# A block-causal row-maximum pass in an attention block: 32 queries of four heads as one stationary

## The chip, the cores and the metric

The kernel runs on one core of a Trainium2 chip. The metric is device time of one execution in microseconds (us). Before the change the median of three runs is 342.84 us (342.61 to 344.3). A core has a matrix engine (TensorE, PE in the profile, with its weight loads as PEld), VectorE (DVE), ScalarE (ACT), GpSimd (POOL) and SyncE (SP), whose queue issues this kernel's DMAs. Engines run their instructions in program order and meet through semaphores.

## The reference

The reference is one transformer layer on four sequences of 256 tokens with 512 features, in fp32. A vector per sequence gives two shifts, two scales and two gates (`mod`). The first half is attention, the second a gated feed-forward part:

```python
h = _layernorm(x) * (1 + ca) + sa
x = x + ga * attn(h, Wq, Wk, Wv, Wo)
h = _layernorm(x) * (1 + cb) + sb
x = x + gb * ffn(h, w12, b12, w3, b3)

# attn: 32 query heads of 16, 8 key/value heads, each shared by 4 query heads, rotary q and k
scores = einsum('bkgqd,bkmd->bkgqm', qg, k) / sqrt(16)
scores = where(causal, scores, -inf)
attn = softmax(scores, axis=-1)
out = einsum('bkgqm,bkmd->bkgqd', attn, v)
```

The softmax subtracts each row's maximum over the keys up to its own position. It is this maximum that the change is about.

## The kernel before, in words

The work goes by sequence (b, four "batches"), and inside one by two tiles of 128 tokens. The order of all steps on all engines is one list written out by hand, SCHEDULE (lines 54 to 93): FIRST brings batch 0 through attention and begins batch 1; MIDDLE, used twice, runs the rest of the maxima of a batch beside the feed-forward part of the batch before and the projections of the batch after; LAST ends batches 2 and 3. A step's number follows its name, as in `max.1.3`, batch 1's fourth step. Each engine walks the whole list and emits its part of each step, so the list is the order on every engine, and on SP's queue too.

The steps that matter here, for one batch:

- `ln`, `xn`, `tr` normalise a token tile, transpose it on PE, and DVE evicts it with scale and shift into `h_t` (L598, four evictions per tile).
- `qk.b.0` and `qk.b.1` project two of the four query heads of every group each, for all 256 tokens (L757; 16 matmul records, one fp32 matmul shows as two); `qk.b.2` projects keys (L763) and values (L766). ACT copies the result out of PSUM (L457; the values by L464). Then the rotation: DVE multiplies by the sine (L612, two halves), POOL by the cosine (L408), DVE adds (L620). The fp32 result is split into three bf16 pieces: ACT rounds (L471), DVE subtracts (L626), ACT rounds again (L476), POOL subtracts (L413, the step `low`). SP then issues six DMAs per chunk (L350), which stack six pairs of pieces as 96 rows in `q_st` and `k_st`, so that one bf16 matmul over 96 rows gives a product of nearly fp32 precision. A chunk uses one of two buffers of `raw`, `shuf` and `pieces`; ACT's L471 of a chunk therefore waits until the DMAs of the chunk two before have landed.
- `max.b.0` to `max.b.11` compute scores with queries as rows, only to find the maximum. A step fills two PSUM banks (1024 columns). Per bank PE first writes the causal mask with an identity as stationary (L787), then adds one product per head (L791; 128 queries stationary, keys moving). DVE reduces both banks (L637). The first four steps do query tile 0 (128 keys, four heads a bank), the other eight do tile 1 (256 keys, two heads a bank). PE fills one pair of banks while DVE reduces the other. The first step of a batch waits for the DMAs of all three chunks.
- `neg.b.qt` splits the negated maxima into three bf16 pieces on DVE (L653, L650); `mt` transposes them (L800), ACT copies them, and one DMA (L358) puts them as three more rows under the queries in `q_st`.
- `st` computes the scores again, transposed (keys as rows, 512 columns per matmul, 99 rows with the maximum in them, L816); ACT takes the exponential (L491), POOL zeroes the masked part (L422), `pv` multiplies by the values (L838), `norm` divides (DVE, L664 to L673), `osplit` and `wo` project the output.
- `up` (L859), `asplit` and `down` are the feed-forward part. `mods` (L731) makes the modulation; `mods.2.0` stands right ahead of `max.0.0` in PE's and DVE's order. `wsplit` splits two weights once (ACT L498, POOL L431).

Of the kernel before, what the change touches and what calls it, by code (L numbers as in the profile page):

```python
# [6 lines left out]
B, S, D = 4, 256, 512  # L7
P = 128
DH = 16
NKV, G = 8, 4  # L10
KC = D // P
NT = S // P
# [18 lines left out]
MSTEPS = [(qt, part) for qt in range(NT) for part in range((qt + 1) * P * NV * G // 1024)]  # L31
NM = len(MSTEPS)
NM0 = sum(1 for qt, part in MSTEPS if qt == 0)
# [72 lines left out]
def build(nc, x, c_t, wmod, wq, wk, wv, wo, w12, w3, b12, b3, rope, ident, ident16, mask16, halves, out):  # L106
# [3 lines left out]
    with ctx:  # L110
# [31 lines left out]
        mask16_sb = sb("mask16_sb", [P, P], BF16)  # L142
# [27 lines left out]
        q_st = [q.rearrange("p (v g s) -> p v g s", v=NV, g=G) for q in (q_st0[:], q_st1)]  # L170
# [94 lines left out]
        def read_out(entry):  # L265
# [8 lines left out]
            if kind == "qk":  # L274
                return (raw_ready, n + 1) if entry[2] < 2 else (v_ready, NH * (entry[1] + 1))
# [10 lines left out]
        def nmasked(b, u):  # L286
            return b * sum(MASKED) + sum(MASKED[:u + 1])

# [3 lines left out]
        def _(sp):  # L292
# [17 lines left out]
            sp.dma_start(mask16_sb[:], mask16).then_inc(got["bf"], 16)  # L310
# [14 lines left out]
            for e in SCHEDULE:  # L325
# [9 lines left out]
                elif e[0] == "low":  # L335
# [8 lines left out]
                    for slot, (pq, pk) in enumerate(PAIRS):  # L344
                        rows = slice(DH * slot, DH * slot + DH)
                        if i < 2:
                            dst, piece_n, w = q_st[b % 2][rows, :, 2 * i:2 * i + 2, :].rearrange("d v g s -> d v (g s)"), pq, 2 * S
                        else:
                            dst, piece_n, w = k_st[rows, b % 2], pk, S
# [3 lines left out]
                elif e[0] == "mt":  # L353
                    _, b, qt = e
                    sp.wait_ge(mt_ready, n + 1)
                    if b >= 2:
                        sp.wait_ge(st_full, 2 * NU * (b - 1))
                    sp.dma_start(q_st[b % 2][PR:SR, :, :, qt * P:(qt + 1) * P].rearrange("t v g s -> t (v g) s"),  # L358
                                 m_t[:, qt]).then_inc(m_stacked[qt], 16)
# [14 lines left out]
        def _(pool):  # L374
# [6 lines left out]
            for e in SCHEDULE:  # L381
# [19 lines left out]
                elif e[0] == "qk":  # L401
                    n = NTH[e]
                    w = 2 * S if e[2] < 2 else S
# [3 lines left out]
                    v = raw[:, n % 2, 0:w].rearrange("p (g s) -> p g s", s=S)  # L407
                    nc.gpsimd.tensor_tensor(v, v, rope_sb[:, 0:1, :].to_broadcast([P, w // S, S]), ALU.mult).then_inc(rcos_ready, 1)  # L408
                elif e[0] == "low":
                    n = NTH[e]  # L410
                    w = 2 * S if e[2] < 2 else S
# [29 lines left out]
        def _(act):  # L441
            act.wait_ge(got["c"], 16)
            nc.scalar.activation(c_exp[:], c_sb[:], ACT.Exp, scale=-1.0).then_inc(silu_exp, 1)
            for e in SCHEDULE:
# [5 lines left out]
                elif e[0] == "qk":  # L450
                    _, b, i = e
                    n = NTH[e]
                    w = 2 * S if i < 2 else S
# [3 lines left out]
                    nc.scalar.copy(raw[:, n % 2, 0:w], bank[:, 0:w]).then_inc(raw_ready, 1)  # L457
                    if i == 2:
# [6 lines left out]
                elif e[0] == "rot":  # L465
                    n = NTH[e]
                    w = 2 * S if e[2] < 2 else S
# [4 lines left out]
                elif e[0] == "split":  # L472
                    n = NTH[e]
                    w = 2 * S if e[2] < 2 else S
# [61 lines left out]
        def _(dve):  # L536
# [10 lines left out]
            for e in SCHEDULE:  # L547
# [54 lines left out]
                elif e[0] == "qk":  # L602
                    n = NTH[e]
                    w = 2 * S if e[2] < 2 else S
# [319 lines left out]
```

## Time and profile before

| | |
|---|---|
| median of 3 runs | 342.84 us (342.61 to 344.3) |
| the profiled execution | span 340.5 us; of its time outside the span the profile tells nothing |
| PE | 275.5 us busy (81% of the span), 1696 matmuls |
| PEld (weight loads) | 190.4 us (56%) |
| DVE | 245.1 us (72%), 443 instructions |
| ACT | 127.3 us (37%) |
| POOL | 122.0 us (36%) |
| mean granted TensorE clock | 0.924 of full |

The profile is of one execution on the chip. Busy time of PE counts pipelined matmuls with their tails, so starts are a better measure of a matmul's price than durations. Idle time of an engine is put down to the instruction that released it. A row of a group has busy us, mean ns of one, and the idle time before it.

### The profile page before, as it was taken

The numbers are of one execution on the slowest core, as the hardware profiler recorded it, in microseconds if no ns is written. First come the engines' busy times: TensorE is split into PE (matmuls) and PEld (weight loads), VectorE is DVE, ScalarE is ACT, GpSimd is POOL, SyncE is SP. The second block draws the span as 40 slices with busy tenths as digits, with TensorE's granted clock in tenths as the row PEclk, the third lists the DMA queues.
The fourth block names the chain that finished last, engine by engine and source line by source line (L and its number), as shares of the span: only waits on it lengthen the run. The fifth ranks groups of instructions, "written<-read, shape, count | busy, mean of one in ns | idle before, by whom it ended". The sixth has DMA issues, their size and how long they took to land.

```text
span 340.5 us, 4684 instructions
## 1 busy us (share of the span) xinstructions
PE 275.5 (81%) x1696; PEld 190.4 (56%) x1696; DVE 245.1 (72%) x443; ACT 127.3 (37%) x197; POOL 122.0 (36%) x94
## 2 busy tenths in 40 slices
PE   1689177687878799898799998988979898847894
PEld 0276025572125589776267788733658773436893
DVE  6226245999699999965999998269998717896222
ACT  1003010244762103298721143996201499420120
POOL 6006200636940234146604342474133045215303
PEclk9979859977599989999999999999978999977999
DMA  7992899735260000752201119310030000001001
GB/s 213 404 387 93 109 119 330 323 98 61 51 92 2 0 34 3 95 77 36 62 0 52 44 28 126 40 47 31 2 93 0 4 3 33 0 0 64 0 0 63
DMA packets 19358, 27.39 MB, mean 80 GB/s; under 512 B 3328, under 2 KB 12672, under 8 KB 18824
## 3 DMA queue, kind: packets, MB, share of 16 engines
q1 hardware_dynamic: 19336, 27.10, 33.4%
q8 instruction: 13, 0.21, 0.3%
q14 instruction: 9, 0.07, 0.1%
HBM read 16.92 MB, written 2.11 MB: 56 GB/s over the span
## 4 chain that ended last, share of the span: by engine, by line
DVE 35%; PE 25%; issue 19%; POOL 10%; DMA 5%; ACT 3%; SPq 2%; POOLq 0%; DVEq 0%
DVE z_sb L669 8%; PE gen_ps L859 8%; DVE mx L637 6%; PE gen_ps L757 4%; PE sc_ps L791 2%; DVE h_t L598 2%; DMA wmod_sb<-in_wmod 2%; DVE z_sb L671 2%; DVE o_sb L673 2%; DVE z_sb L664 2%; SPq L350 2%; DVE shuf L612 2%; DVE o_sb L666 2%; DVE o_lo L679 2%; PE sc_ps L787 2%
## 5 line engine op out<-in xcount | busy, mean ns | idle before, releaser
L859 PE MATMUL gen_ps<-h_t,wmod_sb 128*128 128x128 f32 x512 | 61.6, 281 | 2.4 <-issue 1.5
L859 PEld LDWEIGHTS gen_ps<-h_t,wmod_sb 128*128 128x128 f32 x512 | 60.4, 197 | 5.1 <-DVE a_t L707 2.8
L637 DVE TENSOR_REDUCE mx<-sc_ps 128x4 f32<-128x1024 f32 (+1 forms) x48 | 57.2, 1214 | 0.9 <-PE sc_ps L791 0.8
L491 ACT ACTIVATE probs<-sc_ps 128x1024 f32<-128x1024 f32 x48 | 46.2, 1022 | 11.7 <-PE sc_ps L816 9.8
L422 POOL TENSOR_SCALAR_AFFINE_SELECT probs<-probs 128x2048 f32<-128x2048 f32 x16 | 32.3, 2019 | 37.6 <-ACT probs L491 37.6
L787 PE MATMUL sc_ps<-mask_sb,ident_sb 128*128 128x256 bf16 (+1 forms) x96 | 31.4, 327 | 15.3 <-DVE mx L637 11.5
L408 POOL TENSOR_TENSOR raw<-raw,rope_sb 128x512 f32<-128x512 f32 (+1 forms) x12 | 15.1, 1258 | 53.6 <-DVE shuf L612 53.6
L757 PE MATMUL gen_ps<-h_t,wq_sb 128*128 128x256 f32 x128 | 30.7, 397 | 2.3 <-DVE h_t L598 2.3
L707 DVE SCALAR_TENSOR_TENSOR a_t<-gen_ps,b_sb,act_s 128x128 f32<-128x128 f32 x32 | 9.7, 345 | 29.6 <-ACT act_s L532 29.5
L532 ACT ACTIVATE act_s<-gen_ps,b_sb 128x128 f32<-128x128 f32 x32 | 10.0, 364 | 51.4 <-PE gen_ps L859 51.3
L838 PE MATMUL pv_ps<-probs,v 128*32 128x512 f32 x192 | 26.1, 639 | 3.1 <-DVE o_sb L666 1.5
L757 PEld LDWEIGHTS gen_ps<-h_t,wq_sb 128*128 128x128 f32 x128 | 24.9, 199 | 6.2 <-DVE h_t L598 2.5
L669 DVE RECIPROCAL z_sb<-z_sb 128x256 f32<-128x256 f32 x16 | 27.8, 1739 | 0.0
L427 POOL TENSOR_TENSOR x_sb<-gated,x_sb 128x512 f32<-128x512 f32 x8 | 11.3, 1406 | 40.4 <-DVE gated L698 40.4
L787 PEld LDWEIGHTS sc_ps<-mask_sb,ident_sb 128*128 128x128 bf16 x96 | 9.7, 101 | 25.1 <-DVE mx L637 15.7
L438 POOL TENSOR_TENSOR x_sb<-gated,x_sb 128x512 f32<-128x512 f32 x8 | 10.7, 1340 | 34.8 <-DVE gated L698 34.8
L612 DVE TENSOR_TENSOR shuf<-raw,rope_sb 64x512 f32<-64x512 f32 (+1 forms) x24 | 14.3, 597 | 12.2 <-ACT raw L457 9.5
L387 POOL TENSOR_TENSOR rstd<-var_eps,minus_half 128x1 f32<-128x1 f32 x16 | 12.1, 758 | 30.4 <-DVE var_eps L579 30.4
L598 DVE TENSOR_SCALAR h_t<-gen_ps,scale_sb,shift_sb 128x128 f32<-128x128 f32 x64 | 21.5, 401 | 1.4 <-PE gen_ps L747 1.4
L471 ACT CAST pieces<-raw 128x512 bf16<-128x512 f32 (+1 forms) x12 | 6.6, 547 | 42.1 <-DVE raw L620 35.3
L731 PE MATMUL gen_ps<-wmod_sb,c_silu 128*32 128x512 f32 x48 | 14.8, 766 | 7.8 <-DMA wmod_sb<-in_wmod 7.7
L791 PE MATMUL sc_ps<-k_st,wmod_sb 96*128 96x256 bf16 (+1 forms) x128 | 20.1, 266 | 0.0
(86 smaller groups left out, 499.3 us busy)
## 6 DMA issues: line engine op xcount, KB each, us to landing
wmod_sb<-in_wmod SPq DMA_DIRECT2D x12, 512.0 KB, 11.3
q_st<-pieces SPq DMA_DIRECT2D x24, 128.0 KB, 5.0
wmod_sb<-pieces SPq DMA_DIRECT2D x24, 128.0 KB, 4.4
x_sb<-in_x SPq DMA_DIRECT2D x4, 512.0 KB, 9.8
wmod_sb<-in_w SPq DMA_DIRECT2D x1, 2048.0 KB, 13.9
gate_sb<-gate_dram SPq DMA_DIRECT2D x8, 256.0 KB, 3.6
out<-x_sb SPq DMA_DIRECT2D x8, 256.0 KB, 2.0
k_st<-pieces SPq DMA_DIRECT2D x24, 64.0 KB, 2.9
```

The costliest lines, as they stand in the source:

```text
L408: nc.gpsimd.tensor_tensor(v, v, rope_sb[:, 0:1, :].to_broadcast([P, w // S, S]), ALU.mult).then_inc(rcos_ready, 1)
L422: nc.gpsimd.affine_select(out=v, in_=v, compare_op=ALU.is_ge, fill=0.0, base=0, pattern=[[0, NJ * G], [1, P]], channel_multiplier=-1).then ...
L491: nc.scalar.activation(probs[:, n % 3, j:j + 2], sc_ps[:, j:j + 2], ACT.Exp, scale=DH ** -0.5).then_inc(exp_done, 1)
L598: ins = nc.vector.tensor_scalar(h_t[which - 1][:, c, t * P:(t + 1) * P], bank[:, c * P:(c + 1) * P], scale_sb[:, which - 1, c, b:b + 1], s ...
L612: nc.vector.tensor_tensor(shuf[dst, n % 2, 0:w].rearrange("p (g s) -> p g s", s=S), raw[src, n % 2, 0:w].rearrange("p (g s) -> p g s", s=S ...
L637: nc.vector.reduce_max(mx[:, qt, part * heads:(part + 1) * heads], sc_ps[:, 2 * (s % 2):2 * (s % 2) + 2].rearrange("p b n -> p (b n)").rea ...
L669: nc.vector.reciprocal(z_sb[:, w], z_sb[:, w]).then_inc(norm_step, 1)
L757: last = nc.tensor.matmul(bank[:, (g % 2) * S:(g % 2 + 1) * S], wq_sb[:, k, g], h1[:, k], start=(k == 0), stop=(k == KC - 1))
L787: nc.tensor.matmul(heads[:, :, qt * P:kw], ident16_sb[:], mask16_sb[:].unsqueeze(1).to_broadcast([P, per_bank, P]), start=True, stop=False ...
L791: last = nc.tensor.matmul(heads[:, i], q_st[b % 2][0:PR, v, g, qt * P:(qt + 1) * P], k_st[0:PR, b % 2, v, 0:kw], start=False, stop=(i == p ...
L838: last = nc.tensor.matmul(pv_ps[h][32 * j:32 * j + 32, :], v1[:, b % 2, kt, h, j], probs[:, n % 3, j], start=first, stop=final, skip_group ...
L859: last = nc.tensor.matmul(bank[:, s * S + m * P:s * S + (m + 1) * P], w12_sb[:, k, col:col + P], h_t[1][:, k, t * P:(t + 1) * P], start=(k ...
```

## The change

The stationary of the maximum pass is now, per group of four heads, 32 queries of each head (4 x 32 = 128 rows). A block of 32 queries needs keys only up to its own end, so block j of 0 to 7 uses 32 (j + 1) keys. The mask covers the 32 diagonal columns alone: a stationary whose 32 rows repeat an identity four times, times a moving operand of 32 columns. Blocks of 32 to 256 keys are packed into banks so that a batch has again twelve steps, four for tile 0 (one or two banks) and eight for tile 1.

For this the queries lie in `q_st` by tile, group, 32-block, head and query. So a query chunk is now one token tile of all four heads in place of two heads of all tokens: the chunks are tile 0 of the queries, keys and values, tile 1 of the queries, in this order (CHUNK). The projection of tile 0 waits for that tile's `h_t` alone. ACT's copy out of PSUM does the reordering, the rotation tables are read per block with the heads repeated, and the transposed scores read their queries through a view that restores the old order. The first maximum step of a batch waits for keys and query tile 0, the fifth for query tile 1. SCHEDULE is as before.

```diff
-MSTEPS = [(qt, part) for qt in range(NT) for part in range((qt + 1) * P * NV * G // 1024)]
+QB = 32
+NB = P // QB
+def max_steps():
+    steps = []
+    for j in range(NT * NB):
+        per_bank = min(NV, 512 // ((j + 1) * QB))
+        per_bank = NV // -(-NV // per_bank)
+        v = 0
+        while v < NV:
+            banks = min(2, (NV - v) // per_bank)
+            steps.append((j, v, banks, per_bank))
+            v += banks * per_bank
+    return steps
+MSTEPS = max_steps()
+CHUNK = [0, None, 1]
...
-        q_st = [q.rearrange("p (v g s) -> p v g s", v=NV, g=G) for q in (q_st0[:], q_st1)]
+        q_st = [q.rearrange("p (t v n) -> p t v n", t=NT, v=NV) for q in (q_st0[:], q_st1)]
...
+        def blocks(tile, i):
+            if CHUNK[i] is None:
+                return tile[:, 0:S].unsqueeze(1).unsqueeze(1)
+            return tile[:, 0:2 * S].rearrange("p (j g q) -> p j g q", j=NB, g=G)
+        def rope_of(rows, k, i):
+            if CHUNK[i] is None:
+                return rope_sb[rows, k, :].unsqueeze(1).unsqueeze(1)
+            t = CHUNK[i]
+            one = rope_sb[rows, k, t * P:(t + 1) * P].rearrange("p (j q) -> p j q", j=NB).unsqueeze(2)
+            return one.to_broadcast([one.shape[0], NB, G, QB])
...
+                        nc.scalar.copy(blocks(raw[:, n % 2], i).rearrange("p j g q -> p g j q"),
+                                       bank[:].rearrange("p (g j q) -> p g j q", g=G, j=NB)).then_inc(raw_ready, 1)
...
-                    nc.vector.reduce_max(mx[:, qt, part * heads:(part + 1) * heads],
-                                         sc_ps[:, 2 * (s % 2):2 * (s % 2) + 2].rearrange("p b n -> p (b n)").rearrange("p (h k) -> p h k", k=kw),
+                    nc.vector.reduce_max(mx[:, qt].rearrange("p (v j) -> p v j", j=NB)[:, v:v + banks * heads, j % NB].rearrange("p (b h) -> p b h", b=banks),
+                                         sc_ps[:, 2 * (s % 2):2 * (s % 2) + banks, 0:heads * kw].rearrange("p b (h k) -> p b h k", k=kw),
...
-                    pe.wait_ge(h_ready[0], NT * (b + 1))
+                    pe.wait_ge(h_ready[0], NT * b + (1 if CHUNK[i] == 0 else NT))
...
-                        for g in (2 * i, 2 * i + 1):
+                        w = slice(CHUNK[i] * P, (CHUNK[i] + 1) * P)
+                        for g in range(G):
                             for k in range(KC):
-                                last = nc.tensor.matmul(bank[:, (g % 2) * S:(g % 2 + 1) * S], wq_sb[:, k, g], h1[:, k],
+                                last = nc.tensor.matmul(bank[:, g * P:(g + 1) * P], wq_sb[:, k, g], h1[:, k, w],
...
                     if s == 0:
-                        for i in range(3):
-                            pe.wait_ge(*stacked(b, i))
+                        pe.wait_ge(*stacked(b, CHUNK.index(None)))
+                    if s in (0, NM0):
+                        pe.wait_ge(*stacked(b, CHUNK.index(qt)))
...
-                    for k in range(2):
-                        nc.tensor.matmul(heads[:, :, qt * P:kw], ident16_sb[:], mask16_sb[:].unsqueeze(1).to_broadcast([P, per_bank, P]),
+                    for k in range(banks):
+                        scores = sc_ps[:, 2 * (s % 2) + k, 0:heads * kw].rearrange("p (h k) -> p h k", k=kw)
+                        nc.tensor.matmul(scores[:, :, j * QB:kw], diag_sb[:, 0:P], diag_sb[:, P:P + QB].unsqueeze(1).to_broadcast([P, heads, QB]),
                                          start=True, stop=False, skip_group_check=True)
-                        for i in range(per_bank):
-                            v, g = divmod((part * 2 + k) * per_bank + i, G)
-                            last = nc.tensor.matmul(heads[:, i], q_st[b % 2][0:PR, v, g, qt * P:(qt + 1) * P],
+                        for i in range(heads):
+                            v = v0 + k * heads + i
+                            last = nc.tensor.matmul(scores[:, i], q_st[b % 2][0:PR, qt, v, (j % NB) * P:(j % NB + 1) * P],
...
-                        last = nc.tensor.matmul(sc_ps[:, j].rearrange("p (g q) -> p g q", q=P), k_st[0:SR, b % 2, v, kt * P:(kt + 1) * P],
-                                                q_st[b % 2][0:SR, v, :, qt * P:(qt + 1) * P], start=True, stop=True)
+                        last = nc.tensor.matmul(sc_ps[:, j].rearrange("p (g j q) -> p g j q", g=G, j=NB), k_st[0:SR, b % 2, v, kt * P:(kt + 1) * P],
+                                                q_st[b % 2][0:SR, qt, v].rearrange("p (j g q) -> p g j q", j=NB, g=G), start=True, stop=True)
```

## Rows read from the trace of the kernel before

**Rows 1.** The page, part 4: the chain that ended last, by engine.

```profile
DVE 35%; PE 25%; issue 19%; POOL 10%; DMA 5%; ACT 3%; SPq 2%; POOLq 0%; DVEq 0%
```

**Rows 2.** Windows: busy us (x instructions) of each engine, TensorE clock, DMA.

```profile
161.00:179.00 18.00, 15.63 (x98) 7.49 (x91) 17.69 (x33) 8.53 (x12) 6.50 (x5) 1.00 0.12 33
178.60:206.10 27.50, 25.74 (x176) 21.29 (x175) 26.42 (x45) 6.11 (x13) 11.22 (x9) 1.00 0.21 48
...
247.40:271.60 24.20, 19.99 (x146) 16.66 (x146) 21.29 (x43) 4.18 (x8) 6.14 (x6) 0.86 0.13 35
...
251.50:257.40 5.90, 5.90 (x28) 4.42 (x29) 5.74 (x12) 0.00 (x0) 0.12 (x1) 0.50 0.24 71
```

**Rows 3.** Waits of PE, 178.6 to 206.1; of DVE, 161 to 209.

```profile
PE sc_ps L787 <- DVE mx L637: 1.8, 3, 1.2
...
DVE gated L698 <- PE gen_ps L717: 2.8, 1, 2.8
```

**Rows 4.** Groups by line and form: xcount, busy us, mean ns, idle before.

```profile
L859 PE MATMUL gen_ps<-h_t,wmod_sb 128*128 128x128 f32 x512 | 61.6, 281 | 2.4 <-issue 1.5 <-DVE a_t L707 0.9
...
L637 DVE TENSOR_REDUCE mx<-sc_ps 128x4 f32<-128x1024 f32 x32 | 38.3, 1215 | 0.6 <-PE sc_ps L791 0.4
...
L757 PE MATMUL gen_ps<-h_t,wq_sb 128*128 128x256 f32 x128 | 30.7, 397 | 2.3 <-DVE h_t L598 2.3
...
L637 DVE TENSOR_REDUCE mx<-sc_ps 128x8 f32<-128x1024 f32 x16 | 19.2, 1212 | 0.3 <-PE sc_ps L791 0.3
L816 PE MATMUL sc_ps<-q_st,k_st 99*128 99x512 bf16 x48 | 15.9, 442 | 4.4 <-ACT probs L491 2.6 <-DMA q_st<-m_t 1.3 <-DVE mx L637 0.5
...
L698 DVE TENSOR_TENSOR gated<-gen_ps,gate_sb 128x512 f32<-128x512 f32 x16 | 11.0, 685 | 10.3 <-PE gen_ps L717 10.1
...
L457 ACT COPY raw<-gen_ps 128x512 f32<-128x512 f32 x8 | 4.7, 585 | 36.5 <-PE gen_ps L757 36.5
...
L464 ACT COPY v<-gen_ps 128x128 f32<-128x128 f32 x8 | 1.8, 276 | 0.0
```

**Rows 5.** Timeline of PE, 58 and 122 us: start, duration, group.

```profile
58.71 0.38 PE L787 MATMUL sc_ps<-mask_sb,ident_sb 128*128 128x512 bf16 x1
58.93 0.39 PE L791 MATMUL sc_ps<-k_st,q_st 96*128 96x128 bf16 x4
59.15 0.38 PE L787 MATMUL sc_ps<-mask_sb,ident_sb 128*128 128x512 bf16 x1
...
122.55 0.28 PE L787 MATMUL sc_ps<-mask_sb,ident_sb 128*128 128x256 bf16 x1
122.67 0.38 PE L791 MATMUL sc_ps<-k_st,wmod_sb 96*128 96x256 bf16 x2
122.90 0.27 PE L787 MATMUL sc_ps<-mask_sb,ident_sb 128*128 128x256 bf16 x1
```

**Rows 6.** Timeline of batch 0, to 64 us: start, duration, group, [idle before].

```profile
18.08 2.15 PE L757 MATMUL gen_ps<-h_t,wq_sb 128*128 128x256 f32 x6 [2.34 <-DVE h_t L598]
...
29.18 1.77 POOL L408 TENSOR_TENSOR raw<-raw,rope_sb 128x512 f32<-128x512 f32 x1 [0.39 <-DVE shuf L612]
...
33.09 1.16 POOL L413 TENSOR_TENSOR pieces<-shuf,pieces 128x512 bf16<-128x512 f32 x1 [2.13 <-ACT pieces L476]
...
34.33 7.79 SPq L350 DMA_DIRECT2D q_st<-pieces  x12
...
43.42 0.40 ACT L471 CAST pieces<-raw 128x256 bf16<-128x256 f32 x1 [6.80 <-DMA q_st<-pieces]
...
53.43 0.38 PE L787 MATMUL sc_ps<-mask_sb,ident_sb 128*128 128x512 bf16 x1 [2.02 <-DMA k_st<-pieces]
...
55.20 3.67 PE L757 MATMUL gen_ps<-h_t,wq_sb 128*128 128x256 f32 x16
...
62.23 4.51 POOL L431 TENSOR_TENSOR wo_lo<-probs,wo_hi 128x2048 fp32r<-128x2048 f32 x1
...
63.23 3.54 DVE L653 TENSOR_SCALAR m<-mx 128x32 bf16<-128x32 f32 x1
```

More of the change, by code:

```diff
@@ L28 @@
 SR = PR + NPIECE
-MSTEPS = [(qt, part) for qt in range(NT) for part in range((qt + 1) * P * NV * G // 1024)]
+QB = 32
[12 more added lines that the diff above has]
+MSTEPS = max_steps()
 NM = len(MSTEPS)
-NM0 = sum(1 for qt, part in MSTEPS if qt == 0)
+NM0 = sum(1 for j, v, banks, heads in MSTEPS if j < NB)
+CHUNK = [0, None, 1]
 UNITS = [(qt, h, kt) for qt in range(NT) for h in range(NH) for kt in range(qt, -1, -1)]
@@ L345, in _ @@
                         rows = slice(DH * slot, DH * slot + DH)
-                        if i < 2:
-                            dst, piece_n, w = q_st[b % 2][rows, :, 2 * i:2 * i + 2, :].rearrange("d v g s -> d v (g s)"), pq, 2 * S
+                        if CHUNK[i] is not None:
+                            dst, piece_n, w = q_st[b % 2][rows, CHUNK[i]], pq, 2 * S
                         else:
@@ L452, in _ @@
                     n = NTH[e]
-                    w = 2 * S if i < 2 else S
+                    w = 2 * S if CHUNK[i] is not None else S
                     act.wait_ge(full, n2 + 1)
@@ L456, in _ @@
                         act.wait_ge(rest_ready, n - 1)
-                    nc.scalar.copy(raw[:, n % 2, 0:w], bank[:, 0:w]).then_inc(raw_ready, 1)
-                    if i == 2:
+                    if CHUNK[i] is None:
+                        nc.scalar.copy(raw[:, n % 2, 0:w], bank[:, 0:w]).then_inc(raw_ready, 1)
+                    else:
+                        nc.scalar.copy(blocks(raw[:, n % 2], i).rearrange("p j g q -> p g j q"),
+                                       bank[:].rearrange("p (g j q) -> p g j q", g=G, j=NB)).then_inc(raw_ready, 1)
+                    if CHUNK[i] is None:
                         if b >= 2:
@@ L466, in _ @@
                     n = NTH[e]
-                    w = 2 * S if e[2] < 2 else S
+                    w = 2 * S if CHUNK[e[2]] is not None else S
                     act.wait_ge(rot_ready, n + 1)
@@ L473, in _ @@
                     n = NTH[e]
-                    w = 2 * S if e[2] < 2 else S
+                    w = 2 * S if CHUNK[e[2]] is not None else S
                     act.wait_ge(rest_ready, n + 1)
@@ L603, in _ @@
                     n = NTH[e]
-                    w = 2 * S if e[2] < 2 else S
+                    w = 2 * S if CHUNK[e[2]] is not None else S
                     dve.wait_ge(raw_ready, n + 1)
@@ L622, in _ @@
                     n = NTH[e]
-                    w = 2 * S if e[2] < 2 else S
+                    w = 2 * S if CHUNK[e[2]] is not None else S
                     dve.wait_ge(high_ready, n + 1)
@@ L883, in constants @@
     ident = np.eye(P, dtype=f)
-    mask16 = np.where(row[None, :] > row[:, None], f(NEG), f(0)).astype(bf16)
+    place, future = np.zeros((P, P), f), np.zeros((P, QB), f)
+    place[:QB] = np.tile(np.eye(QB), G)
+    future[:QB] = np.where(row[None, :QB] > row[:QB, None], f(NEG), f(0))
+    diag16 = np.concatenate([place, future], 1).astype(bf16)
     halves = np.stack([row % 32 < 16, row % 32 >= 16], 1).astype(f)
     return {"rope": rope, "halves": halves, "ident": ident, "ident16": ident.astype(bf16),
-            "mask16": mask16}
+            "diag16": diag16}
 def kernel(L0_attn_x, L0_attn_Wq, L0_attn_Wk, L0_attn_Wv, L0_attn_Wo, L0_ffn_w12, L0_ffn_b12, L0_ffn_w3, L0_ffn_b3,
```

43 lines of the change are left out of this document (19 added, 24 removed).

## The prediction

> **What bounds the kernel now.** I read the chain that ended last first: DVE holds 35% of it, PE 25%, and 19% is issue time of neither [rows 1]. So no single engine is the bound, and the next view has to be by stage. The windows over one batch's middle stage show it: from 161 to 179 us DVE is busy for 17.69 of 18.00 us, from 178.6 to 206.1 for 26.42 of 27.50 while PE is busy for 25.74 of the same 27.50, and in the last batch's stage (247.4 to 271.6) neither is full [rows 2]. The reader is to see two engines that are both nearly full in the stretch in which the maxima of one batch run beside the projections of the next. The waits then say who waits: PE stands 1.8 us before its mask matmul for DVE's reduction, and DVE has one real gap, 2.8 us before that stretch [rows 3]. DVE sets the pace there and PE is close behind it. The groups by form give the price of what the change touches: 48 reductions of 1.21 us [rows 4], 57.5 us of DVE.
>
> **The steps stay twelve.** By the new list a batch has one step each for the 32-query blocks 0 to 3 and two each for blocks 4 to 7: 4 + 8, as before, so the written order of the work is untouched and each old step has one successor.
>
> **DVE.** A batch's twelve reductions read 12 x 1024 = 12,288 columns now. After the change they read 256, 512, 768 and 1024, then twice 640, 768, 896 and 1024: 9,216. The price of a column: 512 columns out of the same kind of buffer take 685 ns, 1024 take 1212 to 1215 [rows 4], so 1.03 ns a column over a fixed 158 ns. Whether a row of eight maxima or of four is made changes 3 ns [rows 4], so the shorter groups of 32 to 256 columns should cost nothing by themselves. 3,072 columns x 1.03 = 3.2 us a batch: 0.8 in the first step, 0.5 and 0.3 in the next two, 1.6 in the last eight.
>
> **PE.** A step of query tile 0 is two masks of 512 columns (0.22 us each) and twice four products of 128 (0.22 for four); one of tile 1 is two masks of 256 (0.12) and twice two products of 256 (0.23 for two), all by the distance between starts [rows 5]. A batch: 8 x 0.44 + 16 x 0.35 = 9.1 us. After it there are 22 masks with 2,048 columns in place of 8,192, and 64 products with 9,216 in place of 12,288. If columns alone count (0.43 ns each, the 0.22 us of 512 [rows 5]) that is 4.8 us. If no matmul with its weight load takes less than the 0.055 us of a 128-column one, 24 products (0.7 us together) and 16 masks (0.4) rise to that and it is 5.9 us. I take 5.5: 3.6 us less a batch, bounds 3.2 and 4.3. Four product pairs, each with its own weights, in 0.22 us is the nearest row and the shorter ones can't exceed it. The Trainium skill would have it otherwise: "TensorE: Matmul & The Clock Gate", section LDWEIGHTS, gives 128 columns / 1.2, about 107 ns, to each load. That would make 86 loads 9.2 us, as much as the 9.1 now, so PE would gain nothing; the 0.055 us pairs disagree with it as a price per matmul. I keep it as a rival below.
>
> **Query projections.** A query matmul moves 128 columns where it moved 256, and there are twice as many with twice the weight loads. This is the edit that could cost, and the trace has the like of it: 512 fp32 matmuls of 128 columns are busy for 61.6 us (0.12 each) and 128 of 256 columns for 30.7 (0.24 each) [rows 4]. Per column they are equal, so the added loads hide behind the streaming: 0, bounds -0.2 to +0.5 us a batch.
>
> **Layouts in runs of 32.** The copy on ScalarE that reorders the queries writes runs of 32; the copy of the values already writes runs of 16 and takes 276 ns for 128 columns beside 585 for 512 contiguous ones [rows 4]: nothing. The two multiplies by the rotation read runs of 32 on DVE and GpSimd, and the probability scores (L816) read their moving operand in runs of 32 bf16. No row has these. Below I put 0, above twice the time: a second 0.22 us for each of 96 score matmuls (512 columns each [rows 4], at 0.22 by [rows 5]), and for the multiplies 0.7 us on DVE per chunk and 1.8 on GpSimd (the 1.77 of [rows 6]), mostly beside slack. I take 0 for all, nearest to the ScalarE pair.
>
> **Batch 0.** Here the reordering of the chunks pays, not the columns. The queries of tile 0 need only tile 0 of the normalised input, so of the 2.34 us that the first projection waited for eight evictions [rows 6] half goes: 1.2. The second chunk is now keys and values, half as wide in the rotation: GpSimd's 1.77 us multiply, which the split of chunk 0 stands behind, shrinks by 0.9, so the last piece (33.09) and the twelve DMAs (34.33) start 2.1 us earlier [rows 6]. ScalarE's 6.80 us wait for those DMAs at 43.42 ends that much earlier, and with it the modulation matmuls that stand ahead of the first maximum step. That step waited 2.02 us more for the keys' DMA [rows 6], which was the last of 18 and is now among the first 12: gone, and what is late next is the modulation. The two steps ahead of the next query projection took 53.43 to 55.20; with one bank each (one mask of 256, eight products) they take about 1.1: 0.7 less. So the projection at 55.20 starts 2.1 + 2.0 + 0.7 = 4.8 us earlier, and behind it come the negation at 63.23 and the GpSimd weight split at 62.23 that holds it for 3.54 us [rows 6]; they move together. The eight reductions after it, with DVE dense, give 1.6. Sum 6.4; 6.0 taken, for the orders on ScalarE and SP that I can't follow to the end; bounds 1.6 (columns alone) and 7.5.
>
> **Batches 1 and 2.** The first reduction lies in DVE's full stretch at 161 to 179: 0.8. In 178.6 to 206.1 DVE loses 2.4 us of work, PE its 1.8 us of waiting and some 2.6 of work, so DVE stays the later one and 2.4 is the most. The handshake on two banks between the two will not be perfect: 2.7 of 3.2 each, bounds 1.8 and 3.2.
>
> **Batch 3.** 1.3 us of the reductions lie where DVE is full (before 247.4), 1.9 where PE runs at half clock: in 251.5 to 257.4 the granted clock is 0.50, that is 1.2 GHz, and the 28 matmuls there cost double [rows 2], so that a column taken off PE counts double too. 2.4, bounds 1.3 and 4.0.
>
> **Sum.** 6.0 + 2.7 + 2.7 + 2.4 = 13.8 us. The profiled execution spans 340.5 us; the median of the runs, 342.84, lies 2.3 above it, which I leave as it is: 340.5 - 13.8 + 2.3 = 329.0 us. All low ends together make 6.5 us (336.3), all high ends 17.9 (324.9).
>
> **Rivals.** (a) The reordering gives nothing in batch 0, because a DMA or the in-order queues of ScalarE and SP hold the first step where it was. For it: that stretch has waits for DMA on three engines. Against: each of them is behind the chunk that moves. Then 1.6 in place of 6.0: 333.4. (b) Weight loads bound the short matmuls, PE's time stays 9.1 a batch. Then 178.6 to 206.1 can only shrink by PE's 1.8 us of waiting, imperfectly (1.0 in place of 1.9), batch 0 loses its 0.7 and batch 3 some 1: 10.3 saved, 332.5. Against it stand the 0.055 us pairs. (c) PE, with less to do, stands idle more and the granted clock falls in more places. One stretch at 0.50 like that of [rows 2] (5.9 us) costs up to 2.95 us where PE sets the pace; one more per batch in batches 1 to 3 makes 8.9: 337.9. For it: that stretch began just after PE's waits for DVE. Against: PE stays (25.7 - 2.6) / (27.5 - 2.4) = 92% busy in the middle stages. (d) The other side: the score matmuls read runs of 32 bf16 at half speed. 96 x 0.22 = 21 us on PE, most of it in the PE-bound part after the maxima: 329.0 + 21 = 350. It decides from 13.8 / 96 = 0.14 us per matmul; near that value (or with slow rotations) the gain is just eaten, 342. Against: the masks of now are read in repeated runs of 128 at full speed, but no row has shorter ones.
>
> **Chances.** The forecast 0.58; (a) 0.14; (b) 0.07; (c) 0.08; (d) at full price 0.06; the gain just eaten 0.07. A measurement of this kernel can't tell less than 0.5% (1.7 us) from no change. So faster 0.87, same 0.07, slower 0.06. The range runs from the high ends (324.5) over (a), (b) and (c) to 338; (d) is left out.
>
> **What would show it.** Right: twelve reductions a batch with means between 0.42 and 1.22 us, 44.8 us in all (57.5 - 12.6); the 512-column scores of L816's successor still 0.22 us apart; the first step of batch 0 near 49 us and not 53.4; DVE still without gaps in the middle stages. Wrong: PE's mask and product pairs no closer than 0.1 us; new stretches at clock 0.50; DVE gaps that end at PE in the middle stages, which would mean that PE became the bound; a first step still released by a DMA.

## The result: faster, and by more than forecast

The changed kernel takes 323.59 us median of four runs (321.41 to 323.96), the kernel before 342.77 on the same chip: a ratio of 0.946 (95% interval 0.942 to 0.951). Twice more on other chips the ratio was 0.949 (0.945 to 0.954) and 0.946 (0.941 to 0.951), with medians of 323.66 and 324.64. Forecast were 329.0 us and a range of 324.5 to 338. The direction and most parts were right, the size was not: 13.8 us were forecast, 17.6 to 19.2 came, at and beyond the fast end of the range. Ratios and times leave out executions more than 1.5% above the fastest of their kernel (one of e1's, two each of e5's and e7's below), and the profiles of these three runs, which are of such executions, are not read.

The profiled execution spans 322.0 us. First its chain of what ended last [rows 1]:

```profile
DVE 31%; PE 30%; issue 16%; ACT 9%; POOL 8%; DMA 3%; SPq 1%; POOLq 0%; DVEq 0%; ACTq 0%
```

DVE's share has fallen from 35% to 31% and PE's has risen from 25% to 30%. By this chain PE is near to being the bound, but not past DVE. The windows over the same work as in [rows 2] (us from the start; busy time and instructions of PE, PEld, DVE, ACT and POOL, then clock, DMA share, GB/s):

```profile
147.70:165.50 17.80, 15.23 (x104) 7.20 (x96) 17.38 (x33) 10.27 (x14) 8.96 (x6) 1.00 0.42 60
165.10:190.20 25.10, 22.51 (x200) 20.71 (x199) 24.02 (x45) 5.89 (x13) 10.98 (x9) 1.00 0.20 54
230.60:254.60 24.00, 18.99 (x148) 15.94 (x148) 19.06 (x43) 4.00 (x8) 6.11 (x6) 0.86 0.11 35
236.40:243.20 6.80, 6.51 (x34) 5.69 (x35) 5.73 (x15) 0.00 (x0) 0.75 (x2) 0.50 0.00 0
```

The middle stage took 27.50 us and takes 25.10; DVE was busy for 96% of it before and is now (24.02 of 25.10). The stretch at granted 0.50 in the last batch is still there (6.80 us, all of it in the last row). Now the groups by form that answer to [rows 4] (busy us, mean ns):

```profile
L793 PE MATMUL gen_ps<-h_t,wq_sb 128*128 128x128 f32 x256 | 30.3, 277 | 2.2 <-DVE gated L733 1.1 <-DVE h_t L635 1.1
L852 PE MATMUL sc_ps<-q_st,k_st 99*128 99x512 bf16 x48 | 16.2, 451 | 6.2 <-ACT probs L528 4.6 <-DMA q_st<-m_t 1.3 <-DVE mx L672 0.2
L672 DVE TENSOR_REDUCE mx<-sc_ps 128x4 f32<-128x1024 f32 x8 | 9.6, 1218 | 0.0
L672 DVE TENSOR_REDUCE mx<-sc_ps 128x4 f32<-128x640 f32 x8 | 6.5, 815 | 0.0
L672 DVE TENSOR_REDUCE mx<-sc_ps 128x8 f32<-128x512 f32 x4 | 2.7, 678 | 0.0
L672 DVE TENSOR_REDUCE mx<-sc_ps 128x8 f32<-128x256 f32 x4 | 1.7, 414 | 0.0
```

And all forms together, from the page's part 5:

```profile
L672 DVE TENSOR_REDUCE mx<-sc_ps 128x4 f32<-128x640 f32 (+7 forms) x48 | 44.6, 949 | 0.2
```

Reductions of 256, 512 and 1024 columns take 414, 678 and 1218 ns, and the 48 together 44.6 us; 44.8 were forecast. The query projection in twice as many matmuls is busy for 30.3 us as against 30.7, and the transposed scores, which read their queries in runs of 32, take 451 ns as against 442; by the trace they start 0.216 us apart (median), before and after. So rival (d) is out. The pairs of mask and products that answer to [rows 5] (timeline of PE: start, duration):

```profile
46.95 0.28 PE L823 MATMUL sc_ps<-diag_sb 128*128 128x256 bf16 x1
47.07 0.36 PE L827 MATMUL sc_ps<-k_st,q_st 96*128 96x32 bf16 x8
47.27 0.27 PE L823 MATMUL sc_ps<-diag_sb 128*128 128x256 bf16 x1
47.38 0.40 PE L827 MATMUL sc_ps<-k_st,q_st 96*128 96x64 bf16 x8
...
54.51 0.19 PE L823 MATMUL sc_ps<-diag_sb 128*128 128x64 bf16 x1 [2.05 <-DVE mx L672]
54.53 0.30 PE L827 MATMUL sc_ps<-k_st,q_st 96*128 96x160 bf16 x2
54.67 0.19 PE L823 MATMUL sc_ps<-diag_sb 128*128 128x64 bf16 x1
```

From start to start, eight products of 32 columns take 47.27 - 47.07 = 0.20 us: 25 ns for a product with its own weight load, under the 0.055 us that I took as a floor. A bank of 160-column products takes 0.16. All banks of a batch, by such distances at clock 1.00, make some 5.1 us (5.5 were taken, bounds 4.8 and 5.9), so rival (b), 9.1 us, is out. The records of the loads do last some 0.1 us each, but they start 25 ns apart and overlap. The Trainium skill ("TensorE: Matmul & The Clock Gate", LDWEIGHTS) has about 107 ns for a load of 128 columns; as the price of a product that would make an estimate of 0.86 us for the eight, and the trace disagrees. Another section of that page of the Trainium skill ("Wait — 56ns, not 53.3ns?") gives a floor of some 25 ns between the starts of small matmuls, which I did not weigh; the trace agrees with it.

In batch 0 the order of the steps shows in these lines of the timeline ([rows 6] has those of before):

```profile
16.12 1.13 PE L793 MATMUL gen_ps<-h_t,wq_sb 128*128 128x128 f32 x8 [1.07 <-DVE h_t L635]
...
38.46 0.62 ACT L508 CAST pieces<-raw 128x512 bf16<-128x512 f32 x1 [6.65 <-DMA q_st<-pieces]
...
54.87 4.56 POOL L464 TENSOR_TENSOR wo_lo<-probs,wo_hi 128x2048 fp32r<-128x2048 f32 x1
55.52 3.94 DVE L688 TENSOR_SCALAR m<-mx 128x32 bf16<-128x32 f32 x1
```

The first projection waits 1.07 us where it waited 2.34. ScalarE's wait for the DMAs ends 5.0 us earlier (38.46, before 43.42) and the first maximum step starts at 46.95 where it started at 53.43, released by the modulation and no longer by a DMA. GpSimd's split of a weight still holds DVE's negation (3.94 us, before 3.54): it moved along, as said.

### The profile page after: what moved, and what is told of

It reads as the page before. It is cut to its first block, busy times and chain, and to the rows that moved or that the text cites. A ratio compares the mean times of both kernels' runs of the same rounds, so it can differ in the third digit from the quotient of the medians.

```text
span 322.0 us, 4927 instructions
## 1 busy us (share of the span) xinstructions
PE 259.7 (81%) x1816; PEld 184.9 (57%) x1816; DVE 232.6 (72%) x443; ACT 127.5 (40%) x197; POOL 121.9 (38%) x94
## 4 chain that ended last, share of the span: by engine, by line
DVE 31%; PE 30%; issue 16%; ACT 9%; POOL 8%; DMA 3%; SPq 1%; POOLq 0%; DVEq 0%; ACTq 0%
PE gen_ps L895 11%; DVE z_sb L704 6%; DVE mx L672 4%; ACT probs L528 4%; PE gen_ps L793 4%; PE gen_ps L766 3%; DVE shuf L649 3%; PE pv_ps L874 2%; PE sc_ps L852 2%; DVE o_sb L708 2%; PE sc_ps L827 2%; DMA q_st<-pieces 2%; DMA wmod_sb<-in_wmod 2%; DVE z_sb L706 2%; DVE o_lo L714 2%
## 5 line engine op out<-in xcount | busy, mean ns | idle before, releaser
L672 DVE TENSOR_REDUCE mx<-sc_ps 128x4 f32<-128x640 f32 (+7 forms) x48 | 44.6, 949 | 0.2
L793 PE MATMUL gen_ps<-h_t,wq_sb 128*128 128x128 f32 x256 | 30.3, 277 | 2.2 <-DVE gated L733 1.1
L793 PEld LDWEIGHTS gen_ps<-h_t,wq_sb 128*128 128x128 f32 x256 | 29.2, 192 | 2.7 <-DVE h_t L635 1.3
L823 PE MATMUL sc_ps<-diag_sb 128*128 128x64 bf16 (+2 forms) x88 | 18.8, 216 | 13.6 <-DVE mx L672 11.8
L823 PEld LDWEIGHTS sc_ps<-diag_sb 128*128 128x128 bf16 x88 | 9.0, 102 | 22.2 <-DVE mx L672 12.7
L420 POOL TENSOR_TENSOR rstd<-var_eps,minus_half 128x1 f32<-128x1 f32 x16 | 11.4, 710 | 27.2 <-DVE var_eps L616 27.2
L852 PE MATMUL sc_ps<-q_st,k_st 99*128 99x512 bf16 x48 | 16.2, 451 | 6.2 <-ACT probs L528 4.6
```

The source lines that it names most:

```text
L672: nc.vector.reduce_max(mx[:, qt].rearrange("p (v j) -> p v j", j=NB)[:, v:v + banks * heads, j % NB].rearrange("p (b h) -> p b h", b=banks ...
L793: last = nc.tensor.matmul(bank[:, g * P:(g + 1) * P], wq_sb[:, k, g], h1[:, k, w], start=(k == 0), stop=(k == KC - 1))
L823: nc.tensor.matmul(scores[:, :, j * QB:kw], diag_sb[:, 0:P], diag_sb[:, P:P + QB].unsqueeze(1).to_broadcast([P, heads, QB]), start=True, s ...
L852: last = nc.tensor.matmul(sc_ps[:, j].rearrange("p (g j q) -> p g j q", g=G, j=NB), k_st[0:SR, b % 2, v, kt * P:(kt + 1) * P], q_st[b % 2] ...
```

## Where the extra microseconds lie

Both kernels have the same 443 instructions on DVE in the same order, so the lead of the changed kernel can be read at each: end of the instruction before minus its end after. The table takes the lead of three profiles of the changed kernel (mean) less their lead at 14.9 us, before any of the change acts: there the first DMA had landed 0.04 to 0.79 us earlier, which differs from run to run. The two runs beside it are e3 and e4 below.

| lead, us, at (time before) | after | columns alone (e3) | order alone (e4) | forecast for the step before it |
|---|---|---|---|---|
| 24.8, first projection done | 2.85 | -0.06 | 2.84 | 1.2 |
| 60.2, second projection done | 6.7 | 1.0 | 5.8 | 4.8 in all |
| 116, batch 0 done | 9.1 | 1.9 | 4.9 | batch 0: 6.0 |
| 161 | 12.4 | 4.0 | 7.3 | batch 1: 2.7 |
| 206 | 15.0 | 6.7 | 7.1 | batch 2: 2.7 |
| 272 | 16.2 | 9.8 | 6.7 | batch 3: 2.4 |
| 319, end | 17.8 | 11.5 | 6.9 | 0 |

Batch 0 gave 9.1 in place of 6.0 and the stage after the last maximum, for which I had no term, 1.6. Batches 1 to 3 gave 7.1 where 7.8 were forecast. Half of the first excess (1.56 of 3.1) and all of the second lie on stretches in which the granted clock was 0.50 before and is 1.00 now. The clock rows of the two pages, before and after, show all such stretches (a digit is a fortieth of the span, in tenths of the full clock; 9 is 0.9 or more):

```profile
PEclk9979859977599989999999999999978999977999
```

```profile
PEclk9999669875879799999999999999968999989999
```

The first of the two is the first projection: it lasted from 18.08 to 23.49 and lasts from 16.12 to 19.97.

```profile
20.00:24.00 4.00, 4.00 (x15) 3.32 (x14) 0.00 (x0) 0.51 (x1) 0.00 (x0) 0.72 1.05 387
```

```profile
16.00:20.00 4.00, 3.88 (x34) 3.88 (x35) 1.29 (x5) 0.03 (x1) 0.00 (x0) 1.00 1.05 389
```

The first fence is the kernel before in its projection (clock 0.72), the second the kernel after in its own (1.00). The lead of 2.85 us there is 1.27 of waiting and 1.56 of the projection itself. The second excess is at the end: in the kernel before, the output projection and the feed-forward matmuls behind it ran at 0.50 (first fence; 302.2 to 309.0 and 312.4 to 315.8 us), in the kernel after the output projection alone (second fence; 287.6 to 291.0).

```profile
304.57 0.77 PE L715 MATMUL gen_ps<-wo_hi,o_hi 128*128 128x512 f32 x1 [4.41 <-DVE o_lo L679]
...
312.37 5.44 PE L859 MATMUL gen_ps<-h_t,wmod_sb 128*128 128x128 f32 x32 [1.51 <-issue]
```

```profile
287.64 0.76 PE L750 MATMUL gen_ps<-wo_hi,o_hi 128*128 128x512 f32 x1 [4.41 <-DVE o_lo L714]
...
295.48 3.81 PE L895 MATMUL gen_ps<-h_t,wmod_sb 128*128 128x128 f32 x32 [1.50 <-issue]
```

The first 32 records of the feed-forward part took 5.44 us and take 3.81: that is the 1.6.

## The experiments

Theory T: DVE sets the pace in the stages of the maxima, the order of the chunks pays in batch 0, and the two add up. Its rivals are named with each run. Ratios are to the kernel before on the same chip, with 95% intervals.

**e3: columns alone.** The chunks in the order of before (queries, queries, keys and values), and the first projection waits for both tiles.

```diff
-CHUNK = [0, None, 1]
+CHUNK = [0, 1, None]
-                    pe.wait_ge(h_ready[0], NT * b + (1 if CHUNK[i] == 0 else NT))
+                    pe.wait_ge(h_ready[0], NT * (b + 1))
```

> The changed kernel with keys and values as the third chunk again and the first projection waiting for both token tiles: what is left is the shorter columns on PE and DVE and the new layout. Theory T (the missed gain lies in batch 0, where the order of the chunks and the early start pay about 6 us and the shorter columns the rest, some 13): 330 us, with the first reduction of batch 0 at about 54 us as before. Rival R (the columns make nearly all of it and the order only moves slack): 324 to 326 us.

Measured: 330.89 us, 0.972 (0.966 to 0.978). The forecast has 1.6 + 0.7 + 2.7 + 2.7 + 2.4 = 10.1 us for the columns; the trace has 9.8 to batch 3's end and 11.5 in all, the last 1.6 in the stage behind.

**e4: order alone.** New layout, order and early start, but every block of tile t with all 128 (t + 1) keys, and a mask of 128 columns.

```diff
-                    qt, kw = j // NB, (j + 1) * QB
+                    qt, kw = j // NB, (j // NB + 1) * P
```

> The changed kernel with its layout, chunk order and early start, but every 32-query block reads the keys up to the end of its 128-token tile and the mask covers 128 columns: PE and DVE have as many columns, matmuls and steps as before the change. Theory T: 342.8 - 6 = 337 us, first reduction of batch 0 near 50 us. Rival R: 341 to 343 us.

Measured: 334.57 us, 0.979 (0.976 to 0.982). The lead is 5.8 us at the second projection (4.1 forecast for it) and 6.9 at the end. At the end columns and order add up: 11.5 + 6.9 = 18.4 where both together gave 17.8. Stage by stage they don't: at the end of batch 0 the two runs have 1.9 + 4.9 = 6.8 and the changed kernel 9.1.

**e5 and e6: the columns of one engine.** In e5 PE computes all columns and DVE reads the short ones; in e6 PE computes the short ones and DVE reads 1024 per reduction (some twice).

```diff
@@ e5, the reduction (PE as in e4) @@
+                    ... .rearrange("p b (h k) -> p b h k", k=kw)[:, :, :, 0:end]
@@ e6, the reduction @@
+                    twice = bass.AP(once.tensor, once.offset, [*once.ap[:3], [step, times], [1, width]])
+                    nc.vector.reduce_max(mx[...], twice, AX.XY)
```

> PE writes all columns of the tile as before the change, DVE reduces only the columns that a block needs. Theory T (DVE sets the pace of the maximum stretches): most of the column gain stays, 326 us (2 to 3 us behind the changed kernel, the most of it in the half-clock stretch of batch 3 and the two steps ahead of the second projection of batch 0). Rival P (PE sets the pace): 332 us or more.

> PE writes only the needed columns, DVE reads 1024 elements in each of the 48 reductions as before the change (a block's columns are read in overlapping or repeated windows). Theory T: DVE's 12.8 us come back nearly whole where DVE is dense: 333 us. Rival P: 326 us or less.

Measured: e5 325.5 us (324.02 and 327.0), 0.952 (0.947 to 0.958); e6 335.41, 0.980 (0.974 to 0.986). e6 is no faster than e4, which has neither: PE's shorter matmuls alone brought nothing. DVE's are worth the difference of e4 and e5, 2.7%; all four executions of e5 (324.02 to 330.67) lie under all of e4 and e6 (from 331.93 on). In e6 what PE saves turns into waiting, and its profile is at granted 0.50 for 51.4 us where that of e4 is for 38.6, so in this half of the edit the mechanism of rival (c) may show; no run tells what it cost. PE's wait for DVE's reductions, of the kernel before, of e6 and of the kernel after (total us, times, longest):

```profile
PE sc_ps L787 <- DVE mx L637: 11.5, 12, 2.2
```

```profile
PE sc_ps L827 <- DVE mx L677: 17.3, 16, 3.0
```

```profile
PE sc_ps L823 <- DVE mx L672: 11.8, 10, 2.5
```

**e1 and e2: one half of the order each.** e1 has only the first line of e3's diff (keys and values last, early start kept), e2 only the second (early start undone). Theory S: the early start gains by the clock too; theory O: the order of the chunks is all.

> As the changed kernel, but the chunks come in the order queries 0, queries 1, keys and values; the projection of query tile 0 still starts on its own tile. Theory S (the early start is a gain of its own: the first projection ended 3.5 us earlier in the changed kernel, of which only 1.2 are waiting): some 3.5 us faster than columns alone, 327 to 328 us, no stretch at half clock at the first projection. Theory O (the order of the chunks makes all of batch 0's extra gain, an early start is lost again where the keys wait for both tiles): about 331 us, as with the columns alone.

> As the changed kernel, but the first projection waits for both tiles of its input, as before the change. Theory S: 325.5 to 327 us, and the granted clock of 0.50 comes back in the first projection (18 to 23 us). Theory O: 323.5 to 324.5 us, no more than the 1.2 us of waiting lost at the start and that taken up by the DMA waits behind it.

> The changed kernel once more, on the chip of the other three: 0.942 to 0.951 of before, 322 to 325 us, by every theory.

Measured: e1 327.89 us, 0.959 (0.955 to 0.963); e2 326.42, 0.957 (0.953 to 0.960); the changed kernel 323.66, 0.949 (0.945 to 0.954). The times fit S and its mechanism falls. e2 waited 2.35 us and ran its first projection at clock 1.00, where S has 0.50; e8b and e9 below start early, wait 1.51 us and run it at 0.50. So neither the wait nor the early start alone decides on the clock. Against the trace of the changed kernel on the same chip, e2 falls 1.3 us behind by its first DMA, which the edit doesn't touch, and 1.3 by the wait, and keeps both to the end. The wait is what I had priced at 1.2, and the edit's own share is what theory O has.

**e10: the kernel before, with its waits filled.** If PE's idle time brings the clock down, work that nobody reads should hold it up. Eight fp32 products of the identity with itself ahead of the first projection, 16 ahead of the last output projection:

```diff
+WARM = {('qk', 0, 0): 8, ('wo', 3, 1): 16}
+            def warm(n, out):
+                for _ in range(n):
+                    nc.tensor.matmul(out[:, 0:P], ident_sb[:], ident_sb[:], start=True, stop=True, skip_group_check=True)
             for e in SCHEDULE:
+                if e in WARM:
+                    warm(WARM[e], sc_ps[:, 0] if e[1:] == (3, 1) else pv_ps[1])
```

> The kernel before, with products nobody reads (identity times identity, fp32) in two of PE's waits: 8 ahead of the first projection (PE waited 2.34 us there), 16 ahead of the last tile's output projection (4.41 us). Theory K (what the forecast missed is the clock: PE's idle time brought granted 0.50 behind these two waits, and the change lost those stretches): the first projection runs at 1.00, 1.4 to 1.6 us earlier at its end, and the stage behind the last wait gains 1.6 to 2.5 us; in all 338.5 to 340 us against 342. Theory C (the stretches at 0.50 fall where they will, whatever PE does in its waits): same times and same stretches as before, 342 us.

Measured: 340.7 us, 0.9955 (0.9925 to 0.9986). The timeline of its PE: the filler is L725, the projection behind it (L767) starts 0.74 us earlier, by what its first DMA gave, and runs at 1.00.

```profile
14.83 1.95 PE L725 MATMUL pv_ps<-ident_sb 128*128 128x128 f32 x16
17.34 7.14 PE L767 MATMUL gen_ps<-h_t,wq_sb 128*128 128x256 f32 x32 [0.56 <-DVE h_t L601]
...
303.02 0.47 PE L718 MATMUL gen_ps<-wo_hi,o_hi 128*128 128x512 f32 x1 [0.88 <-DVE o_lo L682]
...
310.84 5.44 PE L869 MATMUL gen_ps<-h_t,wmod_sb 128*128 128x128 f32 x32 [1.50 <-issue]
```

The lead over before grows by 1.68 us in the projection: the missing 1.56 is the clock. By 104 us all but 0.66 of it is gone again. At the end the output projection runs at 1.00 (its matmuls start 0.23 to 0.31 us apart, before 0.42 to 0.57), and that gains nothing. The feed-forward part behind it is at 0.50 from 310.9 to 314.3 and takes 5.44 us for its first 32 records, as it did before (312.4 to 315.8, 5.44 us). Where the waits were filled the falls went, as theory K has it; of the 2 to 3.5 us that it gave for the total, 1.6 came by the medians, and the trace shows 0.8 of it behind the first DMA.

**e11 to e14: the changed kernel, with waits filled.** The same filler at 16 products in each of two waits ahead of the modulation in front of the first maximum step (`tr.1.1.0`, `tr.1.1.1`) and at the last output projection (e11); also 3 and 9 in two maximum steps of batch 0 (e12); those of batch 0 alone (e13); those of batch 0 and all three waits at the end (e14).

```diff
+WARM = {('tr', 1, 1, 0): 16, ('tr', 1, 1, 1): 16, ('wo', 3, 1): 16}    # e11
+WARM = {('tr', 1, 1, 0): 16, ('tr', 1, 1, 1): 16, ('max', 0, 6): 3, ('max', 0, 9): 9}    # e13; e12 has ('wo', 3, 1): 16 too
+WARM = {..., ('wo', 3, 1): 16, ('tr', 2, 3, 0): 10, ('up', 3, 0, 0): 6}    # e14: e12's, and these
```

> The changed kernel with 16 such products in each of three of PE's waits: ahead of the two transposes of batch 1's first input (4.56 and 4.14 us of waiting, behind which the modulation ahead of the first maximum step took 5.43 us at 0.50), and ahead of the last output projection (4.41 us). Theory K: the modulation takes 2.7 to 3.6 us as its like do at 1.00, the first reduction comes some 2 us earlier, the output projection loses 1.6 us: 319 to 321 us. Theory C: 323.6 us, or later by what the added products hold up.

> The last one with 3 and 9 more such products ahead of the seventh and tenth maximum step of batch 0, where PE waited 0.85 and 2.14 us for DVE and the granted clock fell to 0.50 for 13.6 us behind it. Theory K: the scores and products with the values of batch 0 (69 to 83 us) run at 1.00; they wait for ScalarE's exponentials in turns, so 0.5 to 2 us more, 317.5 to 320.5 us. Theory C: as the one before, or slower.

> The changed kernel for comparison on the same chip: 322 to 325 us by either theory.

> The changed kernel with the unread products in the four waits of batch 0 alone, none ahead of the last output projection. There the filled wait had moved the stretch at 0.50 from the output projection (12 matmuls, wanted late) to the feed-forward products that PE must do one after the other, and the lead over the kernel before shrank by 1.2 us in that stage, where that of the changed kernel grew by 1.6. Theory K: 2.8 us less than with that fill, 320 to 321.5 us against 323.5 of the changed kernel. Theory C: 323 to 324 us.

> The same, with all three waits of the end filled one after the other (16 products ahead of the last output projection, 10 ahead of the last tile's transposes, 6 ahead of its feed-forward part), so that no stretch at 0.50 should be left from there to the last products. Theory K: as the former or up to 1 us faster, 319 to 321.5 us. Theory C: 323 to 325 us.

Measured: e11 323.45 us, 0.945 (0.939 to 0.951); e12 323.32, 0.942 (0.937 to 0.947); the changed kernel on the same chip 324.64, 0.946 (0.941 to 0.951). On another chip e13 320.44, 0.938 (0.934 to 0.942), and e14 321.32, 0.939 (0.934 to 0.944). e11 and e12 miss theory K's times and are no faster than the changed kernel, as theory C has it; e13 meets K's range and e14 is in it too. The modulation ahead of the first maximum step, in the changed kernel and in e11:

```profile
41.59 5.43 PE L766 MATMUL gen_ps<-wmod_sb,c_silu 128*32 128x512 f32 x16
```

```profile
41.13 3.63 PE L776 MATMUL gen_ps<-wmod_sb,c_silu 128*32 128x512 f32 x16 [0.60 <-DVE h_t L638]
```

Filled waits make 5.43 us into 3.63, and the first reduction of e11 comes 1.8 us earlier, apart from what its first DMA gave. At the end of e11 the feed-forward part is at 0.50 (290.6 to 297.4), its first 32 records take 6.62 us where the changed kernel takes 3.81, and of a lead of 20.9 us 1.25 was lost:

```profile
291.50 6.62 PE L905 MATMUL gen_ps<-h_t,wmod_sb 128*128 128x128 f32 x32 [1.51 <-issue]
```

The expectation for e13 puts that down to the filler at the last output projection. But e13 has no filler there, and its profile shows the same: 6.65 us for these records, and 1.27 us lost. So it is not shown that a filled wait moves a fall into the next stage. e14 fills all waits there, and its window from 284 to 300 us has clock 1.00, the window of e11 0.79:

```profile
284.00:300.00 16.00, 10.85 (x56) 9.55 (x55) 8.67 (x20) 0.93 (x3) 8.11 (x8) 0.79 0.10 33
```

```profile
284.00:300.00 16.00, 13.57 (x103) 12.24 (x102) 11.41 (x26) 2.32 (x4) 8.88 (x8) 1.00 0.10 34
```

For all that e14 is no faster than e13. e13 and e14, beside e7 below, are the fastest kernels of this study, by their ratios some 0.9% under the mean of the changed kernel's three; their intervals and its just overlap. In e13's six executions the time falls as the mean granted clock rises, from 323.67 us at 0.942 to 319.94 at 0.972. So about 3 us of the 323.6 still hang on PE's clock, and no more is shown than that.

**e7 to e9: two other edits of the changed kernel.** e7 makes the lower piece of `wo` on DVE, behind the first negation, and not on GpSimd, whose split holds DVE for 3.94 us. e8b gives ScalarE two of the four evictions of each normalised tile. e9 has both.

```diff
@@ e7, DVE behind neg.0.0 (GpSimd no longer makes wo_lo) @@
+                        nc.vector.tensor_tensor(wo_lo[:]..., raw_w[0], wo_hi[:]..., ALU.subtract).then_inc(w_lo, 1)
@@ e8b, ScalarE at tr (DVE: for c in range(KC // 2)) @@
+                    act.wait_ge(h_ready[which - 1], NT * b + t + 1)
+                    for c in range(KC // 2, KC):
+                        ins = nc.scalar.activation(h_t[which - 1][:, c, ...], bank[...], ACT.Identity, scale=..., bias=...)
```

> As the changed kernel, but the lower piece of wo is made on DVE, behind the first negation of batch 0, in place of GpSimd, whose 4.56 us split held DVE for 3.94 us there. If DVE sets the pace behind that place: 3.94 us of waiting go and about 2.2 us of subtraction (2048 columns, by the price of 1.03 ns a column) come, 1 to 2 us faster than the changed kernel (321.5 to 322.5). If the products with the keys set it there: no difference (323.5).

> As the changed kernel, but of the four evictions of each normalised tile ScalarE makes two, behind DVE's two: DVE loses 32 instructions of 0.40 us, 12.8 us in all, ScalarE gains 32. Theory T (DVE sets the pace in the stages of the maxima): 4 to 8 us faster than the changed kernel, 316 to 320 us. Theory P (PE sets it since the change): at most 1 us faster, 322.5 to 324, or slower where PE waits for the second engine.

> The last two edits together: the lower piece of wo on DVE, and half of the evictions on ScalarE. Theory T: both gains, 315 to 319 us. Theory P: as the changed kernel, 322 to 324.

Measured: e7 319.9 us (two executions, 319.87 and 320.0), 0.938 (0.933 to 0.943), against 0.949 (0.945 to 0.954) of the changed kernel on that chip: about 1% faster. Only these two executions carry that, and on top of e8b the same edit gains nothing (e9), so its gain is not settled. e8b took 326.65 us, 0.960 (0.953 to 0.967), and e9 328.18, 0.961 (0.956 to 0.966): no faster than the changed kernel, more likely slower. DVE lost 11.4 us of work and the kernel got no faster (page, part 1, of e8b; 232.6 us of DVE in the changed kernel):

```profile
PE 260.6 (80%) x1816; PEld 185.6 (57%) x1816; DVE 221.2 (68%) x411; ACT 139.7 (43%) x229; POOL 122.7 (38%) x94
```

This miss limits theory T. Against the first profile of the changed kernel, e8b gains 1.0 us between 108 and 154 us and 1.3 between 165 and 242, where DVE sets the pace. It loses 2.1 by the end of the first projection: 0.44 because PE waits 1.51 us for the second engine's evictions in place of 1.07, and 1.63 because the projection is at granted 0.50 (5.44 us in place of 3.81). It loses 2.5 more around 156 us, behind another stretch at 0.50 (153.2 to 156.6) that the changed kernel doesn't have there. So the longer wait accounts for 0.44 us, and whether the edit brings the two falls or they came by chance is not separated.

## Why the forecast fell short, step by step

- **DVE, PE, query projections, layouts.** Right. The price of 1.03 ns a column over 158 ns, taken from two lengths, gave 44.8 us and 44.6 came. PE's 5.5 us a batch were some 5.1; e6 shows that it didn't matter. The layouts were put at 0; DVE's adds and subtracts behind the rotation took 17.8 us over the kernel, 16.4 before, and no run says why.
- **Batches 1 to 3.** Right in sum: 7.8 forecast, 7.1 in the changed kernel, and with columns alone 8.0 (from 1.9 to 9.8). In the parts there is luck. Batch 2 (161 to 206 us), in which neither kernel has a stretch at 0.50, gave 2.6 us in each of the three profiles (2.7 forecast). Batch 3 gave 1.2 in the mean (2.4 forecast, bounds 1.3 and 4.0): 2.8, 1.0 and -0.2 us in profiles that are at 0.50 for 3.4, 6.8 and 10.2 us there (6.8 before). The clock isn't all of it: e4, at 0.50 for none of that stage, gave -0.4.
- **Batch 0, the step that failed: "of the 2.34 us that the first projection waited for eight evictions half goes: 1.2".** The 1.2 was exact (1.27), but the projection behind the wait ran at 0.50 before, and of its 5.4 us 1.56 went too. The sum had a term for the wait and none for the clock behind it. The filled wait gave 1.68 in the kernel before: it is the clock. All three profiles of the changed kernel, and those of e4, e6 and e11 to e14, which start alike, have this projection at 1.00; e2 has it too without the early start, so why it stays at 1.00 is open. The order's steps up to the second projection were otherwise right (4.1 forecast; 5.8 less 1.56 is 4.2 in e4), though GpSimd's multiply in the second chunk shrank by 0.5 us (1.77 to 1.24) where 0.9 was taken, and so was the 0.7 of the two short steps (e6 has 6.4 there and e4 5.8). Another 1.5 us of batch 0 lie among the later maxima and products with the values; no run separates them, and they are not fewer us at 0.50 (17.1 before in that stretch, 17.1 to 20.7 in the three profiles).
- **The end of the kernel.** I had no term for it, since no work there changes. Its 1.6 us came with one stretch at 0.50 less, in the feed-forward part, in e2, e3, e6 and all three profiles of the changed kernel, and not in e4 (0.2), which alone of these has all columns on both engines. But e13 has the short columns and no filler at the end, and there the same part is at 0.50. So what decides on it stays open, and that the gain came is luck as far as is known.
- **The clock, rival (c).** I let it act one way only: falls in more places, slower. The sum of stretches at 0.50 was 52.0 us before and is 41.0 to 44.6 in three profiles of the changed kernel. The page's clock row shows the falls over the whole span; I read the clock in batch 3 alone.
- **The range.** Its fast end was the sum of the high ends of the terms that I had. Without a term for the clock's gain, 3 us were missing from it. Of the 5.4 us between 329.0 and 323.59, 4.0 are the lead of the table (3.1 in batch 0, 1.6 at the end, less 0.7 in batches 1 to 3). Another 0.7 is the first DMA, earlier in that profile, and 0.6 the time outside the span, which I left at 2.3 us and which was 1.7 (323.69 less 322.0). These two no part of the change touches.

## What to carry to other kernels

Read the granted clock over the whole span before pricing an edit: matmuls behind a wait can run at half speed, which here cost 1.6 us behind a wait of 2.3, and an edit may give that back. Price it with both signs, and as uncertain: of two kernels with the same wait there (2.34 and 2.35 us) one fell and one didn't, and three profiles of one kernel differ by 3 us in one stage, of which they spend 3.4 to 10.2 us at 0.50. Where two engines hand buffers to and fro, take columns off the one that the other waits for. Before moving work to another engine, look at who must then wait for that engine.

## What the runs showed of the hardware

- Bf16 products of 32 and of 64 columns, each with its own 128-column weight load, started 25 and some 29 ns apart at clock 1.00; 160 columns took about 0.07 us each.
- Behind eight fp32 products of 128 columns that nobody reads (1.95 us) a projection ran at 1.00 (e10); with 2.34 us of idle time in that place it ran at 0.50 for 3.4 us. With nearly the same wait (2.35 us) e2 stayed at 1.00, and with 1.51 us e8b and e9 ran at 0.50, so the wait alone doesn't decide.
- The rotation's multiply on GpSimd took 1274 ns for 512 columns of queries in runs of 32 (mean of eight; 1524 before, in longer runs), but 1234 ns for the 256 columns of keys (726 before), whose shape is the same in both kernels. No run separates the cause.
